# An LSTM and edge-message kernel: TensorE signals with drains instead of increments on its matrix products

**Profile.** How to read it: one execution, slowest core, us unless ns; L and a number is a source line. 1 busy time by engine, 2 the same in 40 slices (tenths; PEclk the granted TensorE clock), 3 DMA queues, 4 the chain that set the end, 5 groups by cost and what they waited for, 6 DMA issues and landing times. The chain is left out here.

```text
span 2267.6 us, 28360 instructions
## 1 busy us (share of the span) xinstructions
PE 1887.2 (83%) x9418; PEld 1442.4 (64%) x9418; DVE 1717.5 (76%) x3597; ACT 1027.3 (45%) x2273; POOL 1584.8 (70%) x1672
## 2 busy tenths in 40 slices
PE   6489999999999999999878787777777777777866
PEld 5477787777777777777655555555555555545545
DVE  5467777777777777777758777878878878878867
ACT  3566666666666666666543322322323323223222
POOL 0777777777777777777447777777777777777750
PEclk9799999999999999999889999999999999999989
DMA  8777777777777777777322212212221221221111
GB/s 326 226 221 238 235 240 211 211 211 211 211 211 211 211 211 210 210 211 210 93 85 57 59 53 57 59 53 59 57 58 54 57 59 53 57 58 53 54 42 58
DMA packets 121022, 309.39 MB, mean 136 GB/s; under 512 B 29058, under 2 KB 42604, under 8 KB 120876
## 3 DMA queue, kind: packets, MB, share of 16 engines
q0 software_dynamic: 93264, 273.00, 41.5%
q1 hardware_dynamic: 27612, 34.57, 4.5%
HBM read 288.20 MB, written 19.26 MB: 136 GB/s over the span
## 5 line engine op out<-in xcount | busy, mean ns | idle before, releaser
L368 POOL DMA_INDIRECT shared<-gates,seq_index x833 | 788.5, 947 | 307.7 <-issue 251.9
L664 POOL DMA_INDIRECT sender<-table,src_index x832 | 785.3, 944 | 291.6 <-issue 287.6
L710 PE MATMUL bank<-msg,select 128*128 128x256 f32 x1664 | 446.7, 404 | 228.0 <-DVE msg L810 122.7
L444 ACT ACTIVATE bank<-bank,bias 128x512 f32<-128x512 f32 (+1 forms) x663 | 417.2, 634 | 369.7 <-PE bank L403 328.1
L391 PE MATMUL bank<-ident,shared 128*128 128x128 f32 x3332 | 453.5, 280 | 97.9 <-DMA shared<-gates,seq_index 79.2
L710 PEld LDWEIGHTS bank<-msg,select 128*128 128x128 f32 x1664 | 300.0, 194 | 365.2 <-issue 250.8
L391 PEld LDWEIGHTS bank<-ident,shared 128*128 128x128 f32 x3332 | 387.9, 143 | 189.3 <-DMA shared<-gates,seq_index 119.5
L403 PE MATMUL bank<-h_hi,w_lo 128*128 128x512 f32 (+1 forms) x832 | 352.4, 424 | 0.0
L403 PE MATMUL bank<-h_hi,w_hi 128*128 128x512 f32 (+1 forms) x832 | 321.1, 386 | 0.0
L403 PE MATMUL bank<-h_lo,w_hi 128*128 128x512 f32 (+1 forms) x832 | 319.1, 384 | 0.0
L490 DVE TENSOR_TENSOR shared<-bank,shared 128x512 f32<-128x512 f32 (+1 forms) x208 | 137.4, 660 | 220.5 <-ACT shared L444 220.5
(11 more groups left out here) (92 smaller groups left out, 2269.3 us busy)
## 6 DMA issues: line engine op xcount, KB each, us to landing
shared<-gates,seq_index POOLq DMA_INDIRECT x833, 3.7
sender<-table,src_index POOLq DMA_INDIRECT x832, 2.5
gates<-shared SPq DMA_DIRECT2D x49, 256.0 KB, 3.7
feats<-attr_in SPq DMA_DIRECT2D x13, 256.0 KB, 2.7
x<-x_nodes_in SPq DMA_DIRECT2D x12, 256.0 KB, 4.0
table<-up SPq DMA_DIRECT2D x12, 256.0 KB, 2.3
out<-x SPq DMA_DIRECT2D x12, 256.0 KB
shared<-x_t_in SPq DMA_DIRECT2D x3, 704.0 KB, 9.5
```

The lines of the kernel that those rows point to most:

```text
L368: pool.indirect_dma_start(out=rows[:, k % SLOTS, j, :], out_offset=None, in_=t["gates"], in_offset=bass.IndirectOffsetOnAxis(ap=seq_index[ ...
L444: act_e.activation(candidate[:, k % 2, 0:width] if gate == 2 else values, values, ACT.Tanh if gate == 2 else ACT.Sigmoid, bias=bias2[:, ga ...
L664: pool.indirect_dma_start(out=sender[:, hg % 4, j, :], out_offset=None, in_=t["table"], in_offset=bass.IndirectOffsetOnAxis(ap=src_index[: ...
L710: last = pe.matmul(acc_bank[i % 2][:, 0:MSG], select[:, hg % 2, j, :], msg[:, hg % 2, j, 0:8, :].rearrange("p k u -> p (k u)"), start=(til ...
```

**Old kernel.**

| | before |
|---|---|
| time, median of 3 runs | 2268.74 us (2267.74 to 2268.97) |
| the profiled execution: its time, its span | 2269.42 us, 2267.6 us |
| TensorE (PE) busy | 1887.2 us, 83% |
| VectorE (DVE) busy | 1717.5 us, 76% |
| GpSimd (POOL) busy | 1584.8 us, 70% |
| ScalarE (ACT) busy | 1027.3 us, 45% |

**Computes.**

```python
# x: 6250 x 128 nodes; 106250 edges (src, dst), sorted by dst; f32 throughout
def lstm_part(x, src):                       # 17 steps per node
    seq = x[src].reshape(6250, 17, 128)
    h = c = 0
    for x_t in swapaxes(seq, 0, 1):
        i, f, g, o = split(x_t @ w_ih.T + h @ w_hh.T + b)
        c = sigmoid(f) * c + sigmoid(i) * tanh(g)
        h = sigmoid(o) * tanh(c)
    return h @ w_lin.T + b_lin

def edge_part(x, src, dst, attr4, attr8):
    w0, w1, w2, w3 = split(silu(silu(attr8 @ A1 + b1) @ A2 + b2) @ A3)
    # messages from the sender's projected row, attr4 and w0..w3
    message = segment_sum(messages, dst) / 10
    return message @ W_out

x = layernorm(x + lstm_part(x, src))
x = layernorm(x + edge_part(x, src, dst, attr4, attr8))
```

**Patch.** Every increment that a matrix product of these two stages carried is taken off. In its place TensorE executes a `drain`, which completes when the products ahead of it have, and the drain carries the increment. In the LSTM there are three per chunk: one behind the products of gates 0 and 1 together (it adds 2), one behind gate 2, one behind gate 3. In the edges there is one behind each `mlp1`, `mlp2`, `mlp3` and `sum_receivers`, which makes three per half group. The semaphore `s_turned` goes; GpSimd, which used to refill a slot once the slot's last transposes were done, now waits for all four gates of that chunk.

```diff
--- before.py
+++ after.py
@@ -200,7 +200,7 @@
             s_in, s_sumb, s_set, s_hi_x, s_lo_x = (sem(n) for n in ("s_in", "s_sumb", "s_set", "s_hi_x", "s_lo_x"))
             s_row = [sem("s_row_vector"), sem("s_row_scalar")]
             s_store = [sem(f"s_store{i}") for i in range(8)]
-            s_turned, s_gate, s_act = sem("s_turned"), sem("s_gate"), sem("s_act")
+            s_gate, s_act = sem("s_gate"), sem("s_act")
             s_cell, s_tanh, s_hidden = sem("s_cell"), sem("s_tanh"), sem("s_hidden")
             s_ig, s_fc, s_prep, s_count = sem("s_ig"), sem("s_fc"), sem("s_prep"), sem("s_count")
             s_split, s_new, s_hi, s_slot = sem("s_split"), sem("s_new"), sem("s_hi"), sem("s_slot")
@@ -358,10 +358,8 @@
                 def _(pool):
                     pool.wait_ge(s_idx, 64)
                     for k, (step, c) in enumerate(WORK):
-                        if SLOTS <= k < NCH + SLOTS:
+                        if k >= SLOTS:
                             pool.wait_ge(s_gate, 4 * (k - SLOTS + 1))
-                        elif k >= SLOTS:
-                            pool.wait_ge(s_turned, k - SLOTS + 1 - NCH)
                         c0, width = CHUNKS[c]
                         for j in range(width // P):
                             col = (c0 // P + j) * STEPS + step
@@ -388,22 +386,15 @@
                         if k >= 2 and q == 3:
                             pe.wait_ge(s_hidden, k - 1)
                         for j in range(CHUNKS[c][1] // P):
-                            last = pe.matmul(bank[:, j * P:(j + 1) * P], rows[:, k % SLOTS, j, cols], ident[:],
-                                             is_transpose=True, start=(j == 0), stop=False,
-                                             skip_group_check=True)
-                        if step == 0:
-                            last.then_inc(s_gate, 1)
-                        elif q == 3:
-                            last.then_inc(s_turned, 1)
+                            pe.matmul(bank[:, j * P:(j + 1) * P], rows[:, k % SLOTS, j, cols], ident[:],
+                                      is_transpose=True, start=(j == 0), stop=False, skip_group_check=True)
 
                     def from_hidden(k, q):
                         c0, width = CHUNKS[WORK[k][1]]
                         bank, cols = banks[4 * (k % 2) + q], slice(GATES[q] * HID, (GATES[q] + 1) * HID)
                         for w, h in ((w_lo, h_hi), (w_hi, h_lo), (w_hi, h_hi)):
-                            last = pe.matmul(bank[:, 0:width], w[:, cols], h[:, c0:c0 + width],
-                                             start=False, stop=(w is w_hi and h is h_hi),
-                                             skip_group_check=True)
-                        last.then_inc(s_gate, 1)
+                            pe.matmul(bank[:, 0:width], w[:, cols], h[:, c0:c0 + width], start=False,
+                                      stop=(w is w_hi and h is h_hi), skip_group_check=True)
 
                     landed = [0] * SLOTS
                     pe.wait_ge(s_idx, 64)
@@ -418,10 +409,14 @@
                             pe.wait_ge(s_hidden, k - NCH + 1)
                             from_hidden(k, 0)
                             from_hidden(k, 1)
+                        pe.drain().then_inc(s_gate, 2)
+                        if step:
                             from_hidden(k, 2)
+                        pe.drain().then_inc(s_gate, 1)
                         turn_gate(k, 3)
                         if step:
                             from_hidden(k, 3)
+                        pe.drain().then_inc(s_gate, 1)
 
                 @block.scalar
                 def _(act_e):
@@ -676,14 +671,15 @@
                             pe.wait_ge(e_feats[s % 2], 16 * (s // 2 + 1))
                         if g:
                             pe.wait_ge(e_h2, g)
-                        pe.matmul(mlp_bank[:], a1[:, b * P:(b + 1) * P], feats[:, s % 2, :],
-                                  start=True, stop=True).then_inc(e_p1, 1)
+                        pe.matmul(mlp_bank[:], a1[:, b * P:(b + 1) * P], feats[:, s % 2, :], start=True, stop=True)
+                        pe.drain().then_inc(e_p1, 1)
 
                     def mlp2(g):
                         if g >= NGROUP:
                             return
                         pe.wait_ge(e_h1, g + 1)
-                        pe.matmul(mlp_bank[:], a2[:], h1[:, g % 2, :], start=True, stop=True).then_inc(e_p2, 1)
+                        pe.matmul(mlp_bank[:], a2[:], h1[:, g % 2, :], start=True, stop=True)
+                        pe.drain().then_inc(e_p2, 1)
 
                     def mlp3(hg):
                         if hg >= NHALF:
@@ -695,9 +691,9 @@
                             pe.wait_ge(e_msg, hg - 2)
                         for j in range(2):
                             block = 2 * half + j
-                            last = pe.matmul(weight_bank[hg % 3][:, 2 * j * P:2 * (j + 1) * P],
-                                             h2[:, g % 2, block * P:(block + 1) * P], a3[:], start=True, stop=True)
-                        last.then_inc(e_w, 1)
+                            pe.matmul(weight_bank[hg % 3][:, 2 * j * P:2 * (j + 1) * P],
+                                      h2[:, g % 2, block * P:(block + 1) * P], a3[:], start=True, stop=True)
+                        pe.drain().then_inc(e_w, 1)
 
                     def sum_receivers(hg):
                         pe.wait_ge(e_sel, hg + 1)
@@ -707,10 +703,10 @@
                             i = WINDOW_OF[tile]
                             if tile in FIRST and i >= 2:
                                 pe.wait_ge(e_acc, i - 1)
-                            last = pe.matmul(acc_bank[i % 2][:, 0:MSG], select[:, hg % 2, j, :],
-                                             msg[:, hg % 2, j, 0:8, :].rearrange("p k u -> p (k u)"),
-                                             start=(tile in FIRST), stop=(tile in LAST))
-                        last.then_inc(e_half, 1)
+                            pe.matmul(acc_bank[i % 2][:, 0:MSG], select[:, hg % 2, j, :],
+                                      msg[:, hg % 2, j, 0:8, :].rearrange("p k u -> p (k u)"),
+                                      start=(tile in FIRST), stop=(tile in LAST))
+                        pe.drain().then_inc(e_half, 1)
 
                     for g in range(2):
                         mlp1(g)
```

**After the run.** The edit cost 6.3% of the run time.

| | before | after |
|---|---|---|
| time, median of 8 runs | 2268.57 us (2267.74 to 2269.86) | 2410.56 us (2407.64 to 2414.03) |
| ratio, 95% interval | | 1.0627 (1.0615 to 1.0639) |
| span of the profiled execution | 2267.6 us | 2409.2 us |
| TensorE busy | 1887.2 us, 83% | 2085.3 us, 87% |
| ScalarE busy | 1027.3 us, 45% | 1009.7 us, 42% |

The account below looks back on a forecast made before the run. The prediction took GpSimd's gathers to bound the LSTM and GpSimd to fill the edge stage. LSTM drains of 179 us less 117 us of slack left about 62 us; it forecast 2328 us, range 2274 to 2395.

Parts of the forecast that it names:

- its own sum: LSTM: drains cost 179 us, slack covers 117 us, about 62 us are left over as TensorE takes over from GpSimd.
- Who takes over: LSTM: GpSimd sets the pace before; drains use up TensorE's slack, about 62 us are left over, and TensorE takes over.
- The price of a drain: LSTM, TensorE: about 0.27 us each, a 0.17 us bubble plus an estimated 0.10 us for weight load and restart.
- The slack: LSTM, TensorE against GpSimd: 79 us of waits for gathered rows plus 38 us of hidden tail, together 117 us.
- hidden tail: LSTM, end of each of 221 chunks: 0.17 us that the slack hides, 38 us in all.
- The threshold: Both stages: a drain under 0.17 us stays within the slack, GpSimd keeps pace, time stays 2269 us; same 0.16.
- The later signals: LSTM, ScalarE: the first gate starts about 0.7 us later, since one drain signals two gates; nothing waits for it closely.
- The edges: Edge stage: three drains, 0.8 us, just fit TensorE's idle 1.1 us per half group, so nothing is added.

**Why the direction was right and the size was wrong.**

The prediction was slower, 2328 us in a range of 2274 to 2395; the measured 2410.6 us lies outside it. The loss forecast was 59 us above 2269 (its own sum left 62 us over) and the loss measured 142 us.

**The main cause.** In the LSTM the drains stall TensorE until its last product has ended, three times in a chunk: the next product starts 0.48 us after the last one instead of 0.23. With them a chunk of 512 nodes takes TensorE 5.60 us instead of 4.53, which passes the 5.0 us of GpSimd's four gathers, and TensorE sets the pace. Bare drains added to the kernel before, with every signal left where it was, took 2418.3 us. The change with its LSTM drains taken out and the increments back on the products at the same late places took 2268.8 us. The two together isolate the stall: late signals without drains cost nothing, and early signals do not make drains cheaper.

**Who takes over: right.** The prediction said that drains on TensorE would use up its slack against GpSimd and then set the time. After the change GpSimd waits 171.3 us in total for the third drain, and it waited 1.5 us for TensorE before.

**The price of a drain: too small.** This is the first step that failed. The prediction had 0.27 us each, 0.17 us for the end of the last product and an estimated 0.10 us for the restart, 0.81 us per chunk. Measured were 1.07 us per chunk. The parts, read from the starts of TensorE's instructions in the traces before and after: behind the first drain the gap grows from 0.23 to 0.48 us and the next interval from 0.23 to 0.34, together 0.36 us; behind the second from 0.23 to 0.47 us and the four transposes from 0.36 to 0.41, together 0.29 us; behind the third from 0.24 to 0.62 us and the twelve transposes from 1.22 to 1.26, together 0.42 us. In a kernel with that drain alone a chunk took 4.93 us, 0.40 us more. What the prediction left out is the drain instruction's own time: executing each drain twice added 53.0 us over 16 x 39 = 624 drains, 0.085 us each. If the first of two drains takes as much for itself as the second, which was not measured apart, the remainder of the first drain's price is 0.36 - 0.085 = 0.28 us, near the 0.27 that was forecast for all of it. Why the third costs more than the other two was not tested; behind it stand TensorE's waits for the next chunk's rows and banks.

The Trainium skill, "TensorE: Matmul & The Clock Gate", section "Step-by-step: what each phase is for", states that the emptying of one matmul overlaps the fill of the next, which is why a stream costs only its columns. The trace before agrees: products start 0.23 us apart while each is recorded as 0.39 to 0.40 us. A drain gives this overlap up: the product behind one starts 0.48 us after the last.

The Trainium skill, "Perfetto Trace Analysis", section "Tensor Engine Instruction (MATMUL, LD_WEIGHTS)", says that a matmul's recorded end is an estimate. No run here measures that end, and the prices above therefore go by starts.

**The slack: too large.** This is the second step that failed, and the larger error. The prediction took 117 us: all 79.2 us of TensorE's waits for rows, and 0.17 us of hidden tail in each of 221 chunks. But 39.4 us of those waits, 13 of 90, lie ahead of 125 us, in the first step, which has no products with the hidden state and took 61.1 us before and 61.5 us after. A drain later on cannot use them:

```profile
PE bank L391 <- DMA shared<-gates,seq_index: 39.4, 13, 15.3
```

The 16 steps behind it have 77 waits, so the tail counts in less than half of their 208 chunks. Counted by steps, GpSimd needs 49 gathers of 1.25 us, 61.3 us, and TensorE needs 12 full chunks of 4.53 us and 2.83, together 57.2 us, where 2.83 us is the short chunk with its wait for the hidden state. That leaves 4.1 us, 65 us over 16 steps.

With both terms mended the sum is 16 x (12 x 1.07 - 4.1) = 140 us, against 142 measured. The forecast was 179 - 117 and 205 - 65 came, so two errors of 26 and 52 us more than doubled what is left of two large numbers. The 26 us would have been 49 without some luck: the 179 us charge all 221 chunks, and 0.81 us in the 192 full chunks of the 16 steps are only 156 us. The last 2 us of agreement prove little as well, since in the profiled execution after the change three full chunks at a mean granted clock of 0.66 to 0.76 took 7.23 to 8.22 us instead of 5.60, 5.9 us together, which the sum does not hold.

**The threshold: right, and shown.** One drain per chunk behind gate 2, which costs 0.31 us a chunk, left the time at 2268.0 us. One behind gate 3, at 0.40 us, gave 2285.8 us; two, behind gates 0 and 1 and behind gate 2, at 0.70 us, gave 2330.5 us; three, at 1.07 us, gave 2410.6 us. The sum 16 x (12 x price - 4.1), or nothing where that is negative, gives 0, 11, 69 and 140 us for these, and measured were 0, 18, 62 and 142. For the drain behind gate 3, five full chunks at a mean granted clock of 0.65 to 0.74 added 9.0 us to the 11 in the profiled execution. For the two drains the short chunk took 2.32 us instead of 2.83, which makes 61 us of the 69.

**The later signals: right that they cost nothing in the time.** The first gate's activation began 0.43 us after the start of its last product before. After the change it waits for gate 1 as well, and it starts 0.46 us after that gate's last product. With these late signals but no LSTM drains the kernel took 2268.8 us. It is not so that nothing waited closely: there TensorE's 17 waits for the hidden state grew from 17.2 to 26.9 us in total, and GpSimd, which set the pace, hid them. The Trainium skill, "TensorE: Matmul & The Clock Gate", section "The mechanism", states that matmuls end in program order, so that one increment on the last of them stands for all. The kernel at 2268.8 us signals two gates in this way, and it costs nothing that shows.

**The edges: right that nothing is added.** Three drains per half group stay inside TensorE's idle time there: the kernel at 2268.8 us has them, and in the change as a whole, from first to last gather the edges take 1037.5 us before and 1037.6 us after.

**What to carry to other kernels.**

An increment on the last matrix product is free on TensorE, as far as these runs show, while a drain in the middle of a stream costs 0.3 to 0.4 us. A drain shows in the time only once it has used up the engine's slack, so count that slack period by period: the other engine's time for the period less this engine's own, with the waits that have another cause left in. Where a loss is the difference of a cost and a slack of like size, widen the range by the errors of both.

**What the runs showed of the hardware.**

- A second drain directly behind a first one still costs 0.085 us on TensorE (53.0 us for 624).
- The product behind a drain is slow as well: the interval from it to the next one is 0.34 us instead of 0.23. It is 0.31 us behind four transposes without a drain, so the drain alone is not the reason.
- Drains at different places of the same chunk cost 0.31 us and 0.40 us when each stands alone.
- The first full chunk of a step sometimes ran at a lower clock: with one drain behind gate 3, five of 192 full chunks had a mean granted clock of 0.65 to 0.74 and took 6.56 to 7.39 us instead of 4.93.
